# TensorE's products without a reader, taken out of an eight-core vision tower except in its first stages

## The chip, the cores and the metric

One Trainium2 chip, 8 cores, one launch. Each core computes 8 of the 64 images and writes its own part of the output. The time is what the device shows for the slowest core, in microseconds (us).

## The reference

A vision tower of four layers on 64 images. An image becomes 36 patches and two class tokens, so 38 tokens of 192 numbers, and runs through eight blocks with a normalisation ahead of each:

```python
h = h + _L0_attn_ref(_layernorm(h), ...)   # 12 heads, a mean over a table of 50257 rows as offset
h = h + _L0_ffn_ref(_layernorm(h), ...)    # a product with int8 weights
h = h + _L1_attn_ref(_layernorm(h), ...)   # 12 heads with rotary positions
h = h + _L1_ffn_ref(_layernorm(h), ...)    # 8 experts, the best 2 of each token
h = h + _L2_attn_ref(_layernorm(h), ...)   # state space, 384 channels by 16 states, a scan over 38 tokens
h = h + _L2_ffn_ref(_layernorm(h), ...)    # 8 experts with a capacity
h = h + _L3_attn_ref(_layernorm(h), ...)   # 8 heads in parts
h = h + _L3_ffn_ref(h, ...)                # attention and 8 experts, with normalisations of its own
```

Inputs, weights and output are float32; what leaves the tower is `h`.

## The kernel before, in words

Each core holds its 304 tokens in three tiles of 128, 128 and 48 rows by 192 columns. The stages run one after another, and each engine has a list of its own, written by hand, in which semaphores with counters say what an instruction waits for; `stage.end()` lines the engines up between stages. TensorE runs its list strictly in order: an instruction that waits holds all behind it.

The stages, with their times on core 4: patches and the first normalisation; the first attention with the table stream (67 MB by DMA, up to about 132 us); the offset stage; second normalisation and the int8 product (136 to 145); third normalisation and the first rotary attention, `Heads16` (145 to 184); fourth normalisation and the dense experts `experts[0]` (184 to 269); fifth normalisation and `StateSpace` (269 to 382), whose last part is a loop over 8 images by 3 groups of channels, in which VectorE scans (L2507); sixth normalisation and the sparse experts `experts[1]` (382 to 448); seventh and `Parts8`, called L3 (448 to 513); ninth and the second rotary attention, L3f (513 to 550); tenth and `experts[2]` (550 to the end). The expert stages run L1577 and L1611, ten products at a time, in turn, and TensorE is full in them.

`warm(n, b, first)` (L307 to L309) issues n products of a constant of 128 x 128 with one of 128 x 512 (x 256 where `first` is 256), in bfloat16, into bank b. Nothing reads them and nothing waits for them. They stand in TensorE's list ahead of instructions that wait for data of other engines:

- `ln_pe` (L312) issues `warmed` of them ahead of a normalisation's turning products (L323) and `after` of them behind. The normalisations 1, 2, 3, 4 and 10 have 8 ahead, 5 has 18, 6 has 14, 7 has 12, 9 has 24; 4, 9 and 10 have 4, 4 and 6 behind. VectorE's L294 writes the tiles that L323 waits for.
- `SSM_WARMED` (L162): 14 ahead of the input sums L2214, 4 ahead of L2219, three times 6 between the products that spread the queries (L2232) and the sums of squares (L2244), 4 ahead of L2253, 12 ahead of L2200, one in each of the 24 loops ahead of the driving products L2192, and 20 ahead of the output projection L2292.
- `WARMED["L1"]` and `WARMED["L3f"]` (L163): in a rotary attention 7 ahead of the first scores (L659), 8 ahead of the first turn (L680), 3 ahead of each of the three other turns, and 3 ahead of the last mix (L692). A turn makes the probabilities readable for a mix; ScalarE copies them in between (L851), and it copies each mix's result out (L836) before the next mix may begin.
- `WARMED["L3"]`: 12 ahead of the first scores (L1224), 3 ahead of the second, 8 behind the third, and 5 of 256 columns ahead of seven turns (L1245) in the loop of turns, scores and mixes (L1257).
- `WARMED["sparse"]`: 16 ahead of the choices' turn (L1806), 10 ahead of L1441, 4 ahead of the gathering products L1819. VectorE's routing steps stand between these.

That is 360 products. Left as they are: 20 in the patch stage, with a line of their own, 12 in the offset stage (L510), 5 in the int8 product (L2022) and 4 behind each router product (L1431), three times.

Of the kernel before, what the change touches and what calls it, by code (L numbers as in the profile page):

```python
# [37 lines left out]
BANKS = 8  # L38
# [120 lines left out]
Q_TURNS = ((0, 1, 2, 3), (4, 5), (6, 7))  # L159
CONV_ORDER = (0, 1, 2)  # L160

SSM_WARMED = (14, 4, 6, 4, 20, 12, 1)  # L162
WARMED = {"sparse": (16, 10, 4), "L3": (12, 3, 8, 5), "L1": (7, 0, 8, 3, 3), "L3f": (7, 0, 8, 3, 3)}  # L163
D_BANK = (4, 2)
OUTPUT_BANK = (7, 0, 1)
SPARSE_PAIRS = ((0, 1), (2,))
# [5 lines left out]
def build(nc, spec, t_in, out):  # L172
    with ExitStack() as ctx:
# [77 lines left out]
        def cnt(name, base=0):  # L251
            return counts[name].at(base)
# [54 lines left out]
        def warm(n, b, first=0):  # L307
            for _ in range(n):
                nc.tensor.matmul(bank[:, b, first:], constants[:, 0:P], constants[:, first:], start=True, stop=True)  # L309


        def ln_pe(pe, i, cuts=(KD, KD), warmed=8, after=0):  # L312
            warm(warmed, BANKS - 1)
            ready, turned, taken = cnt("normed_ready", TURNS[i] * TILES), cnt("turned", TURNS[i] * TPAIRS), cnt("xT_ready", TURNS[i] * TPAIRS)
            for j in range(TPAIRS):
                tiles = range(2 * j, min(2 * j + 2, TILES))
                if j >= BANKS:
                    pe.wait_ge(taken.sem, taken.done(j - BANKS))
                for t in tiles:
                    pe.wait_ge(ready.sem, ready.done(t))  # L320
                    for k, width in enumerate(cuts):
                        at = t * DIM + k * cuts[0]
                        last = nc.tensor.transpose(bank[0:width, j % BANKS, (2 * k + t % 2) * P:(2 * k + t % 2) * P + ROWS[t]],  # L323
                                                   staged[0:ROWS[t], at:at + width], ident[0:ROWS[t], 0:ROWS[t]])
                last.then_inc(turned.sem, 1)
            warm(after, BANKS - 1)


        probes = iter(range(PROBES))
# [219 lines left out]
        class Heads16:  # L549
            def __init__(self, i, name, rope):  # L550
# [22 lines left out]
                self.per_group = 8 if rope else 4  # L573
                self.pj, self.warmed = PJ_BASE[name], WARMED[name]
                self.g0, self.u0, self.o0 = BASES[name]
# [564 lines left out]
        class Parts8:  # L1140
# [63 lines left out]
            def pe(self, pe):  # L1204
# [7 lines left out]
                def scores(u, n):  # L1212
                    p, j = divmod(n, 3)
                    b, w = n % 2, 3 * u + n
                    if p == 0:
                        pe.wait_ge(first_keys["L3"], 1)
                    else:
                        pe.wait_ge(kbd.sem, kbd.done(u + p))
                    wait_apart(pe, shifted.sem, shifted.freed(w))
                    for img in range(2):  # L1220
                        at = (2 * p + img) * SEQ
                        for half, keys in enumerate(KEYS_OF[j]):
                            own = slice(half * KF, (half + 1) * KF)
                            last = nc.tensor.matmul(bank[img * SLOT:(img + 1) * SLOT, 2 * b + half, 0:NH3 * SEQ], self.qk[own, QUERY[j], at:at + SLOT],  # L1224
                                                    self.kbd[p % 2][own, img, keys].rearrange("p h t -> p (h t)"), start=True, stop=True)
                    last.then_inc(scored.sem, 1)
# [49 lines left out]
                def open_(g):  # L1276
                    u = g * PAIRS
                    warm(WARMED["L3"][0], 7)
                    scores(u, 0)
                    warm(WARMED["L3"][1], 7)  # L1280
                    scores(u, 1)
                    pe.wait_ge(copied.sem, copied.done(g))
                    values(u, 0)
                    scores(u, 2)
                    warm(WARMED["L3"][2], 7)


                def group(g):
                    u, units = g * PAIRS, 3 * PAIRS
                    for n in range(units):  # L1290
                        p, j = divmod(n, 3)
                        if n > 1 and j != 1:
                            warm(WARMED["L3"][3], 7, 256)
                        turn(3 * u + n, n % 2)
# [458 lines left out]
        class SparseExperts(Routing):  # L1753
# [43 lines left out]
            def pe(self, pe):  # L1797
# [3 lines left out]
                self.turn_logits(pe)  # L1801
                warm(WARMED["sparse"][0], 1)
                wait("routed", 0)
# [234 lines left out]
        class StateSpace:  # L2038
# [131 lines left out]
            def pe(self, pe):  # L2170
# [33 lines left out]
                for m in range(6):  # L2204
# [5 lines left out]
                    inc(last, "in_sum")  # L2210
                warm(SSM_WARMED[0], 7)
                for n, c in enumerate(CONV_ORDER):
                    wait("x_ready", n)
                    last = nc.tensor.matmul(bank[0:XP_COLS, 1, 0:GT], self.w_x[:, c, :], self.x[:, c, :], start=(n == 0), stop=(n == CI - 1))  # L2214
                inc(last, "low_sum")
                warm(SSM_WARMED[1], 7)
                wait("low_copied", 0)
# [20 lines left out]
                for c in range(CI):  # L2238
                    for pair in Q_TURNS[c]:
                        spread_q(pair)  # L2240
                    warm(SSM_WARMED[2], 0)
                    wait("dx_squared", c)
# [5 lines left out]
                turn_keys(0).then_inc(keys_turned, 1)  # L2248
                warm(SSM_WARMED[3], 0)

# [4 lines left out]
                inc(last, "factor_spread")  # L2255
                warm(SSM_WARMED[5], 0)
                wait("q_in", STATE // 2 - 1)
# [6 lines left out]
                wait("lists_in", 0)  # L2264
                warm(SSM_WARMED[6], 0)
                drive(0, 0).then_inc(first_driven, 1)
# [398 lines left out]
        def _(pe):  # L2665
# [4 lines left out]
            stage.end()  # L2670
            pe.wait_ge(load_resident, 16)
            ln_pe(pe, 1)
            stage.end()
            layer0.pe(pe)
            stage.end()
            wo_pe(pe)
            wte_pe(pe)
            stage.end()
            ln_pe(pe, 2)
            stage.end()  # L2680
            quant_pe(pe)
# [239 lines left out]
```

## Time and profile before

| | us |
|---|---|
| median of 3 runs | 648.13 |
| lowest, highest | 647.57, 651.41 |
| the profiled execution | 642.14 |
| its span on the slowest core (core 4) | 640.3 |
| its spans on the other cores | 631.3 to 639.3 |
| TensorE busy on core 4 | 523.5 (82%), 3297 products |
| VectorE, ScalarE, GpSimd busy | 440.5, 334.9, 122.3 |

The profile is of one execution, which took 642.14 us; the span runs from the first to the last instruction of a core. Busy times overlap, so a share of 82% bounds nothing by itself. `PEclk` is the clock that the chip granted to TensorE: 1.00 is 2.4 GHz and 0.50 is 1.2 GHz, and a stretch in between holds some of each.

### The profile page before, as it was taken

To read this page: it belongs to the slowest core of one execution; us is meant where nothing else is said; L and a number is where in the kernel's file an instruction comes from. 1 tells how busy PE (TensorE), PEld (TensorE's weight loads), DVE (VectorE), ACT (ScalarE), POOL (GpSimd) and SP (SyncE) were. 2 spreads that over 40 slices of the span, in tenths; PEclk is the share of its full clock that TensorE was granted. 3 is DMA by queue.
4 is the path that set the end of the run, shared out by engine and by line. 5 is a ranking of instruction groups with operands and counts; after the bars stand their busy time and mean duration, and the time that the engine had idled before them with its cause. 6 is when DMAs were issued, how large, how long until landed. Compare 5 with 4: busy or idle time off the path is not lost.

```text
span 640.3 us, 9091 instructions; the slowest of 8 cores (631.3 to 640.3 us)
## 1 busy us (share of the span) xinstructions
PE 523.5 (82%) x3297; PEld 399.9 (62%) x3297; DVE 440.5 (69%) x809; ACT 334.9 (52%) x693; POOL 122.3 (19%) x151
## 2 busy tenths in 40 slices
PE   5544685368998999898756688998999999989996
PEld 2312374135667999755445543897478857679995
DVE  1479857566757998744599975576586355589985
ACT  0765662513467776465465512554254434677861
POOL 0000000021600000126267722100363215000000
PEclk9857598759999999996877889899899999989999
DMA  8999999999200444400000000297000000004100
GB/s 243 331 344 337 339 339 346 350 320 335 87 2 2 173 173 173 172 2 1 0 1 0 2 1 1 80 330 280 1 2 3 1 2 1 1 11 183 67 1 15
DMA packets 9421, 80.80 MB, mean 126 GB/s; under 512 B 1281, under 2 KB 1826, under 8 KB 2466
## 3 DMA queue, kind: packets, MB, share of 16 engines
q1 hardware_dynamic: 9378, 80.23, 36.8%
q8 instruction: 26, 0.43, 0.3%
q14 instruction: 17, 0.14, 0.1%
HBM read 80.00 MB, written 0.23 MB: 125 GB/s over the span
## 4 chain that ended last, share of the span: by engine, by line
PE 55%; DVE 17%; DMA 13%; ACT 6%; issue 4%; DVEq 1%; POOL 1%; ACTq 1%; SPq 1%; PEldq 0%; POOLq 0%; PEld 0%
DMA slot<-in_wte 13%; PE bank L1611 9%; PE bank L309 9%; PE bank L1577 9%; DVE arena L2507 3%; PE bank L1257 3%; PE bank L703 2%; PE bank L692 2%; PE bank L1854 2%; PE bank L669 1%; DVE wte_parts L482 1%; PE bank L1850 1%; PE bank L1865 1%; DVE arena L2495 1%; PE bank L1245 1%
## 5 line engine op out<-in xcount | busy, mean ns | idle before, releaser
L309 PE MATMUL bank<-resident 128*128 128x512 bf16 (+1 forms) x389 | 105.0, 406 | 23.2 <-POOL rounded L2154 10.3
L309 PEld LDWEIGHTS bank<-resident 128*128 128x128 bf16 x389 | 37.3, 105 | 71.5 <-issue 17.9
L1611 PE MATMUL bank<-split_mem 128*128 128x304 f32 x480 | 74.2, 304 | 7.1 <-DVE split_mem L1732 3.9
L1577 PE MATMUL bank<-split_mem 128*128 128x304 f32 x480 | 75.6, 306 | 1.0 <-ACT wide L1654 1.0
L1611 PEld LDWEIGHTS bank<-split_mem 128*128 128x128 f32 x480 | 69.0, 189 | 8.2 <-issue 4.3
L1577 PEld LDWEIGHTS bank<-split_mem 128*128 128x128 f32 x480 | 69.9, 191 | 1.8 <-ACT wide L1654 1.5
L461 ACT ACTIVATE slot<-slot 128x896 f32<-128x896 f32 x45 | 42.2, 938 | 20.0 <-DMA slot<-in_wte 20.0
L482 DVE TENSOR_REDUCE wte_parts<-slot 128x3 f32<-128x2688 f32 x12 | 35.4, 2950 | 16.6 <-DMA slot<-in_wte 16.6
L1732 DVE TENSOR_TENSOR split_mem<-wide,split_mem 128x608 fp32r<-128x608 f32 x48 | 37.9, 789 | 9.9 <-ACT split_mem L1643 9.3
L2168 POOL TENSOR_TENSOR arena<-arena 128x608 f32<-128x608 f32 x24 | 35.7, 1489 | 23.5 <-DVE arena L2495 14.7
L2507 DVE TENSOR_TENSOR_SCAN arena<-arena,bank 128x304 f32<-128x304 f32 x48 | 35.0, 769 | 4.2 <-PE bank L2192 2.7
L1721 DVE TENSOR_TENSOR wide<-wide,bank 128x608 f32<-128x608 f32 x48 | 37.3, 778 | 0.0
L1654 ACT ACTIVATE wide<-bank,late 128x304 f32<-128x304 f32 x48 | 24.4, 514 | 15.6 <-PE bank L1577 13.6
L1654 ACT ACTIVATE wide<-bank,rest 128x304 f32<-128x304 f32 x48 | 24.0, 513 | 13.2 <-PE bank L1577 11.4
L1535 DVE TENSOR_TENSOR split_mem<-slot,split_mem 128x1536 fp32r<-128x1536 f32 x16 | 28.0, 1752 | 0.4
L1643 ACT ACTIVATE split_mem<-wide 128x608 fp32r<-128x608 f32 x32 | 22.6, 706 | 10.7 <-DVE wide L1721 10.6
L333 ACT ACT_TABLE_LOAD x17 | 21.8, 1283 | 11.9 <-DMA resident<-in_resident 11.5
L2389 ACT ACTIVATE arena<-bank 128x296 f32<-128x296 f32 x48 | 17.4, 416 | 20.1 <-PE bank L2200 20.0
L596 POOL MEMSET zT<- 1x304 f32 x2 | 0.7, 346 | 141.8 <-DVEq L2544 135.6
L1520 ACT ACTIVATE split_mem<-slot 128x1536 fp32r<-128x1536 f32 x16 | 23.7, 1482 | 0.8 <-DVEq L2544 0.7
L894 PE MATMUL bank<-arena 96*64 96x456 f32 x32 | 12.0, 895 | 14.1 <-DVE arena L980 9.6
L1542 DVE TENSOR_TENSOR split_mem<-slot,split_mem 128x384 fp32r<-128x384 f32 (+1 forms) x32 | 22.7, 748 | 0.0
(379 smaller groups left out, 1117.6 us busy)
## 6 DMA issues: line engine op xcount, KB each, us to landing
slot<-in_wte SPq DMA_DIRECT2D x27, 1344.0 KB, 17.4
slot<-in_experts SPq DMA_DIRECT2D x24, 1344.0 KB, 7.3
late<-in_late SPq DMA_DIRECT2D x1, 3360.0 KB, 27.7
late<-in_wo SPq DMA_DIRECT2D x1, 1728.0 KB, 18.3
slot<-in_wte SPq DMA_DIRECT2D x3, 448.0 KB, 9.7
rest<-in_rest SPq DMA_DIRECT2D x1, 1281.0 KB, 12.2
arena<-in_patches SPq DMA_DIRECT2D x1, 912.0 KB
arena<-in_w_emb SPq DMA_DIRECT2D x1, 576.0 KB
```

The source lines that it names most:

```text
L309: nc.tensor.matmul(bank[:, b, first:], constants[:, 0:P], constants[:, first:], start=True, stop=True)
L461: last = nc.scalar.activation(x[:, self.j, :], x[:, self.j, :], ACT.Copy, accum_out=wte_parts[:, self.j, self.c:self.c + 1])
L482: nc.vector.tensor_reduce(wte_parts[:, :, c:c + 1], table_chunk(c), AX_X, ALU.add).then_inc(slot_freed[c % SLOTS], 1)
L1520: nc.scalar.activation(self.w1_high[e % 2].bitcast(F32R), self.raw(e)[0], ACT.Copy).then_inc(cnt("w1_high").sem, 1)
L1535: nc.vector.tensor_tensor(self.w1_low[e % 2].bitcast(F32R), self.raw(e)[0], self.w1_high[e % 2], ALU.subtract).then_inc(low.sem, 1)
L1577: last = nc.tensor.matmul(bank[:, n % 4, 0:TOKENS], r32(w), r32(x), start=(i == 0), stop=(i == len(pairs) - 1))
L1611: last = nc.tensor.matmul(bank[:, y, 0:TOKENS], r32(w2[:, f, own:own + P]), r32(x), start=(e == 0 and f == 0 and i in (0, 3)), stop=(e == ...
L1654: nc.scalar.activation(self.hid[e % 2][:, f, :], bank[:, n % 4, 0:TOKENS], ACT.Gelu, bias=self.b1[:, n:n + 1]).then_inc(self.h_ready.sem, 1)
L1721: product = V.tensor_tensor(self.hid[b][:, part], self.hid[b][:, part], gate, ALU.mult)
L1732: V.tensor_tensor(self.hid_low[b][:, part].bitcast(F32R), self.hid[b][:, part], self.hid_high[b][:, part], ALU.subtract).then_inc(self.hid ...
L2168: nc.gpsimd.tensor_tensor(self.weighed[n % 2].rearrange("p (t n) -> p n t", n=STATE), st, self.qb[:, :, img * SEQ:(img + 1) * SEQ], ALU.mu ...
L2507: last = V.tensor_tensor_scan(self.state[n % STATES][:, half * GT:(half + 1) * GT], self.decay[b][:, half * GT:(half + 1) * GT], bank[:, 2 ...
```

## The change

The two tables of counts become zero, and `ln_pe` loses its two calls. The arguments that its callers pass (`warmed=18` and so on) stay and have no effect any more. Waits, buffers, data and all other instructions are the same.

```diff
--- before.py
+++ after.py
@@ -159,8 +159,8 @@
 Q_TURNS = ((0, 1, 2, 3), (4, 5), (6, 7))
 CONV_ORDER = (0, 1, 2)
 
-SSM_WARMED = (14, 4, 6, 4, 20, 12, 1)
-WARMED = {"sparse": (16, 10, 4), "L3": (12, 3, 8, 5), "L1": (7, 0, 8, 3, 3), "L3f": (7, 0, 8, 3, 3)}
+SSM_WARMED = (0, 0, 0, 0, 0, 0, 0)
+WARMED = {"sparse": (0, 0, 0), "L3": (0, 0, 0, 0), "L1": (0, 0, 0, 0, 0), "L3f": (0, 0, 0, 0, 0)}
 D_BANK = (4, 2)
 OUTPUT_BANK = (7, 0, 1)
 SPARSE_PAIRS = ((0, 1), (2,))
@@ -310,7 +310,6 @@
 
 
         def ln_pe(pe, i, cuts=(KD, KD), warmed=8, after=0):
-            warm(warmed, BANKS - 1)
             ready, turned, taken = cnt("normed_ready", TURNS[i] * TILES), cnt("turned", TURNS[i] * TPAIRS), cnt("xT_ready", TURNS[i] * TPAIRS)
             for j in range(TPAIRS):
                 tiles = range(2 * j, min(2 * j + 2, TILES))
@@ -323,7 +322,6 @@
                         last = nc.tensor.transpose(bank[0:width, j % BANKS, (2 * k + t % 2) * P:(2 * k + t % 2) * P + ROWS[t]],
                                                    staged[0:ROWS[t], at:at + width], ident[0:ROWS[t], 0:ROWS[t]])
                 last.then_inc(turned.sem, 1)
-            warm(after, BANKS - 1)
 
 
         probes = iter(range(PROBES))
```

## Rows read from the trace of the kernel before

**Rows 1.** The page: granted clock in 40 slices, the chain by line, costliest group

```profile
PEclk9857598759999999996877889899899999989999
...
DMA slot<-in_wte 13%; PE bank L1611 9%; PE bank L309 9%; PE bank L1577 9%; DVE arena L2507 3%; PE bank L1257 3%; PE bank L703 2%; PE bank L692 2%; PE bank L1854 2%; PE bank L669 1%; DVE wte_parts L482 1%; PE bank L1850 1%; PE bank L1865 1%; DVE arena L2495 1%; PE bank L1245 1%
...
L309 PE MATMUL bank<-resident 128*128 128x512 bf16 (+1 forms) x389 | 105.0, 406 | 23.2 <-POOL rounded L2154 10.3
```

**Rows 2.** Spans and granted clock, by die

```profile
die 0 (median of its cores): 633.9 us, clock 0.909
...
die 1 (median of its cores): 638.2 us, clock 0.903
```

**Rows 3.** Stretches of core 4: us, busy us of each engine, PEclk, DMA share, GB/s

```profile
565.00:571.00 6.00, 3.57 (x21) 2.81 (x22) 5.48 (x8) 4.20 (x7) 0.00 (x0) 1.00 0.00 0
...
571.40:574.80 3.40, 3.40 (x16) 3.40 (x15) 2.56 (x5) 2.97 (x5) 0.00 (x0) 0.50 0.00 0
```

**Rows 4.** L703 on core 4, then core 0 (stretches); L2292 likewise (timeline)

```profile
149.50:158.10 8.60, 8.43 (x32) 5.01 (x32) 1.00 1.02 340
...
151.50:161.80 10.30, 10.12 (x32) 5.87 (x32) 0.83 1.01 344
...
376.81 5.57 PE L2292 MATMUL bank<-late,zT 128*128 128x192 f32 x18 [2.27 <-DVE zT L2521]
...
374.64 3.98 PE L2292 MATMUL bank<-late,zT 128*128 128x192 f32 x18 [0.75 <-DVE zT L2521]
```

**Rows 5.** First rotary attention on core 4: all instructions, L309 alone, ScalarE copy

```profile
172.00:182.00 10.00, 9.94 (x94) 8.34 (x93) 2.09 (x5) 4.46 (x11) 1.90 (x2) 1.00 0.01 2
...
172.00:182.00 10.00, 3.46 (x13) 1.15 (x12) 1.00 0.01 2
...
175.06 0.53 ACT L836 ACTIVATE zT<-bank,rest 96x76 f32<-96x76 f32 x2 [0.71 <-PE bank L692]
```

**Rows 6.** Timeline of core 4: VectorE, then TensorE, in the state space

```profile
282.17 0.47 DVE L2436 TENSOR_TENSOR wide<-arena 128x304 f32<-128x304 f32 x1 [0.24 <-ACT arena L2336]
...
283.80 1.70 PE L2214 MATMUL bank<-wide,late 128*80 128x304 f32 x6
```

**Rows 7.** L309 alone from 291.5 us to the first scan, core 4

```profile
291.50:316.10 24.60, 13.29 (x35) 3.89 (x35) 0.65 0.00 0
```

**Rows 8.** Timeline up to the first scan: core 4, and the last two of core 5

```profile
297.37 1.25 ACT L2362 ACTIVATE arena<-bank 128x608 f32<-128x608 f32 x2 [1.59 <-PE bank L2232]
...
289.14 5.88 DVE L2453 RECIPROCAL wide<-wide 128x304 f32<-128x304 f32 x3
...
305.91 0.16 DVE L2457 COPY norms<-bank 128x3 f32<-128x3 f32 x1 [9.91 <-PE bank L2244]
...
316.05 1.46 DVE L2507 TENSOR_TENSOR_SCAN arena<-arena,bank 128x304 f32<-128x304 f32 x2 [2.66 <-PE bank L2192]
...
292.73 5.88 DVE L2453 RECIPROCAL wide<-wide 128x304 f32<-128x304 f32 x3
...
313.48 1.46 DVE L2507 TENSOR_TENSOR_SCAN arena<-arena,bank 128x304 f32<-128x304 f32 x2 [1.86 <-PE bank L2192]
```

**Rows 9.** A stretch of the scan's loop on core 4

```profile
336.00:352.00 16.00, 10.75 (x50) 8.68 (x51) 15.66 (x24) 8.48 (x28) 12.27 (x10) 0.71 0.00 0
```

**Rows 10.** Sparse experts' routing on core 4: all instructions, then L309 alone

```profile
382.00:400.30 18.30, 15.24 (x78) 7.04 (x77) 11.38 (x42) 4.31 (x10) 4.43 (x8) 1.00 0.00 1
...
382.00:400.30 18.30, 11.19 (x48) 4.55 (x48) 1.00 0.00 1
```

**Rows 11.** L3 on core 4: timeline of one group, and the stage

```profile
473.43 0.72 PE L309 MATMUL bank<-resident 128*128 128x256 bf16 x5
...
473.99 0.82 PE L1245 MATMUL bank<-resident,arena 128*114 128x128 f32 x6
...
475.41 1.59 PE L1257 MATMUL bank<-arena 114*64 114x38 f32 x24
...
461.00:509.00 48.00, 47.94 (x538) 36.98 (x535) 29.49 (x49) 21.76 (x39) 21.55 (x18) 1.00 0.01 2
```

## The prediction

> **What bounds the kernel now.** I began with the page's clock strip, the chain that ended last and the costliest groups [rows 1]. The reader sees three things. The strip is low in the first quarter, then stays at 9 until the nineteenth slice (from 288 us), where it falls to 6 and comes back over seven slices, and it hardly falls later. The chain is first DMA (13%, the table's stream), then mostly TensorE's lines. And L309, the products that nobody reads, stands in the chain with 9%, as much as either product of the dense experts, and on TensorE with 105 us. So the products to be removed do two things: they take time on the chain, and they keep TensorE busy where its own work is thin. Next I read the spans by die [rows 2]: the typical core takes about 636 us (the mean of 633.9 and 638.2), the slowest 640.3, 4.3 more. Last I read every stage's timeline with one question: does the last L309 product end before or after the data that the next real product waits for? And what would the clock do without it?
>
> **What the clock does when TensorE thins out.** [rows 3]: from 565 to 571 us TensorE was busy for 3.57 of 6 us, at the full level (2.4 GHz, granted 1.00). From 571.4 to 574.8 it was busy all the time, at 0.50, the lower level (1.2 GHz). So the clock fell behind a thin stretch, and the stream that came next paid. What that costs [rows 4]: the 32 products of L703 took 8.43 us on core 4 at 1.00 and 10.12 on core 0, where 0.83 was granted in the mean: 1.69. L2292's 18 took 5.57 us on core 4 at the low level and 3.98 on core 0: 1.59. A drop that lasts twice as long would cost 3.4. I take 2.2, between one and two and nearer one, as both pairs show single ones.
>
> **The change part by part.** 360 of 389 products go; no wait, no buffer and no queue changes. All sums are on core 4.
>
> 1. Up to 132 us the chain is the DMA stream of the table [rows 1]: the 8 products of the first normalisation cost and save nothing. If that cover were gone, they would cost at most their busy time, 8 x 0.4 us.
>
> 2. Six dense streams lose the products that kept the clock up ahead of them: L703 (twice: third normalisation and the last attention), L1577 at the start of the first and of the third expert stage, L2208 and L1271. Before each, TensorE waits for a normalisation with nothing else to do. 6 x 2.2 = +13.2. Bounds: 0 (the clock holds) and 6 x 3.4 = 20.4.
>
> 3. Turning and mixing in the two rotary attentions (172 to 182 us is the first). TensorE is busy for 9.94 of 10 us, of which L309 takes 3.46 [rows 5]; and without them each mix would next wait for ScalarE's copy of the one before (L836, 0.53), so I get 2.0 saved at the full clock, not 3.46. But what is left is some 80 products with few columns, and the stage is where the clock would fall: two low stretches of the length of [rows 3] (3.4 us) would do half of 6.8 us of work, +3.4. Minus 2.0 saved, +1.4; I take +1.2 each, so +2.4 in both. Bounds: -2.0 each at the full clock, +4.5 each if all that is left doubles. Behind this work the next late is the attention's projection, which waits on ScalarE's copies as it does now.
>
> 4. Products that end after their data. The clearest: L2214 starts at 283.80 when the 14 L309 end, while its last input was written by 282.64 (L2436, 282.17 + 0.47) [rows 6]: 1.1 us. In eight more places the same reading gives 0.2 to 0.7 each, 3.7 in all (the second, fifth and seventh normalisation, once before the first scores of each rotary attention, once in the state space's small products, twice in the start of L3), 4.8 together. In the stretch from 284 to 289 the small products now at full speed fall to half: +1.0. Sum -3.8; bounds -4.8 and -1.
>
> 5. State space before its scan. Here the clock is low already, and the products only cost: from 291.5 to 316.1 us, 35 of them, 13.29 us, granted 0.65 [rows 7]. Not all of it is gained, since other things are late next. ScalarE's last pair of copies starts at 297.37, held by the products of L2232 [rows 8]; without L309 I place it near 295.8, its square at 297.5, the last two groups of L2232 and L2244 behind it, and the sum that VectorE awaits (L2457, now 305.91) at 299.0: -6.9. Behind it the 4 before L2253 go (-1.1) and of the 12 before the driving product 1.9, as a list that VectorE writes behind L2253 is then late. From this I take off 1.3 for products that would now run at the low clock: -8.6. From VectorE's first reciprocal to its first scan is 26.9 us on core 4 (289.14 to 316.05) and 20.8 on core 5 (292.73 to 313.48), which kept most of its clock; all cores would come to 18.3. So core 5 gains only 2.5.
>
> 6. The scan's 24 loops: each carries one L309 product. VectorE is busy for 15.66 of 16 us [rows 9], so nothing is gained or lost as long as TensorE, at 10.75 of 16 with a granted 0.71, stays behind it. If it did not, the 5 us of slack are the cover. Behind the loop, the 20 products before L2292 cover a wait; that group is at the low clock on core 4 now, so 0 there and +1.6 on most others [rows 4].
>
> 7. Sparse experts' routing: from 382 to 400.3 us TensorE is busy for 15.24 us, 11.19 of it L309 [rows 10]. The 4.05 left, in pieces between VectorE's routing steps, would run at half speed, and each piece is on the chain: +4.0. Bounds: 0 and +6 with L1819, which follows.
>
> 8. L3. The start loses the cover before the scores, one drop: +2.2. Then seven groups of 5 shorter products go, one before each turn (of 256 columns; 0.72 us busy, 0.56 between the end of the product before and the turn's first, 473.43 to 473.99 [rows 11]): -3.9, as each turn's data was ready well before. Over the stage TensorE is busy for 47.94 of 48 us [rows 11], so this is a gain on the path if the clock stays.
>
> Sum on core 4: +13.2 + 2.4 - 3.8 - 8.6 + 4.0 + 2.2 - 3.9 = +5.5. On core 5 the fifth point is -2.5 instead of -8.6: +11.6. Cores 0, 1 and 2 stand as core 5, with 1.6 more in point 6 and 1.7 less on core 0 (its L703 is low already); 3, 7 and 6 lie between. The mean over the eight is +10.4. With the slowest still 4.3 above the typical core, the profiled execution goes from 642.14 to 652.5. The median of the runs shown is 648.13, 5.99 above this execution; the same distance gives 658.5.
>
> On what takes the clock down, the Trainium skill, "TensorE: Matmul & The Clock Gate", section "Why this matters for your kernels", names idle gaps between bursts of products. The drop of [rows 3] followed a stretch with work all through it and short waits between, so the trace shows a fall that this rule would not count. By the rule the stages above, whose waits are short too, would keep the clock, and the sum would be that of the first rival.
>
> **The rivals.** (a) The clock holds without the products (the other side). Then only the gains are left: 2.0 twice (point 3), 4.8, 8.6, 3.9, which is 21.3 on core 4, 15.2 on core 5, 17.4 in the mean: 642.1 - 17.4 + 6.0 = 630.7 us. It decides whether the clock stays at 1.00 after 186, 272, 385, 461, 520 and 555 us. For it speaks that waits there are only 1 to 3 us once the products go. Against: [rows 3], and that from 291.5 to 316.1 us the clock was low even with 13.29 us of L309 in it [rows 7].
>
> (b) Fewer or shorter drops: six at 1.7 (-3.0 against my sum), the mixes stay at full clock (-6.4), routing loses one stretch (-2.2), L3's start none (-2.2), the small products none (-1.0): 14.8 less, 643.7 us, within the noise of the measurement.
>
> (c) The clock falls in L3 and stays low through the loop: 47.94 busy minus 3.9, mostly narrow products, at half speed; a third to two thirds of it low is +15 to +30. 674 to 688 us, at its middle 681. It decides at the first turns, from 467 to 474 us.
>
> (d) That nothing happens because the products are not on the chain is excluded by [rows 1].
>
> **How the numbers follow.** The forecast 0.55, (a) 0.09, (b) 0.19, (c) 0.17. The forecast's own range, from the bounds of points 2, 3 and 7, is 650 to 668. The range 642 to 682 leaves out (a), the upper part of (c) and the lowest of (b), some 0.2 together. About 1% (6.5 us) is what a measurement of this kernel can tell from no change. Faster by over that: (a), 0.09. Within: (b) and the lower part of the forecast, 0.19 + 0.06 = 0.25. Slower: 0.66.
>
> **What would show it right or wrong.** In the changed kernel's profile: a granted clock below 1 in 148 to 158, 172 to 196, 272 to 282, 382 to 400 and 555 to 565 us (points 2, 3, 7); L703's 32 products above 10 us on core 4; the first scan 18.3 us behind the first reciprocal on every core; VectorE still above 15.5 of 16 us in the scan's loop; L3's turns starting right behind the product before, with 1.59 us for the 24 mixing products of L1257 as now [rows 11]. Wrong would be: the strip at 9 through these stages (rival a), or L1257's 24 above 2.5 us through the loop (rival c), or a lower busy share of VectorE in the scan's loop, which has no place in my sum.

## The result, and the profile after

The changed kernel takes 665.02 us (median of 4 runs, 662.84 to 666.92); the kernel before, beside it, 647.85 (640.89 to 651.41). The ratio is 1.030, with a 95% interval from 1.021 to 1.039: slower by 3.0%. Forecast were 658.5 us, which is 1.016 of the 648.13 shown, and a range from 642 to 682. So the direction and the cause that was named hold; the measured time lies in the range, but the forecast ratio lies below the interval. In some executions of every kernel here, pairs of cores are held between the clock's two levels for part of the time (in the profiled one cores 2 and 3, granted 0.81 from 94 to 104, from 160 to 172 and from 232 to 245 us, and 2 is the slowest with 663.4 us), so stages are compared by the median over the eight cores, a ratio with an interval leaves out the executions in which one die is over 1% slower than the other, and the medians in us count all.

The lines of the page that answer to [rows 1], and the dies that answer to [rows 2] (line numbers behind L313 are one or two smaller in the changed kernel: L703 is L701, L2292 is L2290):

```profile
PEclk9757686656756789977566665899679959599999
...
DMA slot<-in_wte 13%; PE bank L1575 10%; PE bank L1609 9%; DVE arena L2505 4%; PE bank L701 3%; PE bank L372 2%; PE bank L690 2%; PE bank L1255 2%; DVE arena L2493 2%; PE bank L1852 2%; DVE wte_parts L480 1%; PE bank L1848 1%; ACT slot L459 1%; PE bank L1863 1%; PE bank L1243 1%
```

```profile
die 0 (median of its cores): 658.5 us, clock 0.775
...
die 1 (median of its cores): 658.7 us, clock 0.780
```

The clock's strip is no longer at 9 between the stages: on the slowest core it goes to 5 to 7 over the eight slices from 282 us on, and to 5 or 6 in three places behind them. L309 is gone from the head of the chain, and the first products of the experts (L1575), the scan (L2505) and the attention's projections (L701, L372) hold larger shares. The typical core went from 636 to 658.6 us, so 22.6 us more. Rows are of cores 4, 5 and 0.

Where the time went, stage by stage. Each number is the time from the start of the first instruction of one line to that of the other in the timelines, the median of the eight cores; the first row and L3's go to the end of the last product. Lines are those of the kernel before.

| from, to | before | after | difference |
|---|---|---|---|
| the 32 products of L703, third normalisation's | 8.4 | 11.25 | +2.85 |
| first attention: first mix (L692) to projection (L374) | 8.35 | 11.55 | +3.2 |
| projection to second products of the experts (L1611) | 22.4 | 25.8 | +3.4 |
| first reciprocal (L2453) to first scan (L2507) | 22.15 | 18.9 | -3.25 |
| the scan's loop | 56.6 | 56.4 | -0.2 |
| output projection (L2292) to gathering (L1819) | 22.05 | 28.1 | +6.05 |
| L1819 to L1850 | 5.45 | 7.2 | +1.75 |
| end of the sparse experts to L3's first scores (L1224) | 12.6 | 15.6 | +3.0 |
| L3: first turn (L1245) to last mix | 41.5 | 41.15 | -0.35 |
| from there to the last attention's L703 | 12.0 | 13.2 | +1.2 |
| L703 to the projection of the last attention | 27.2 | 28.1 | +0.9 |
| from there to the third routing | 11.6 | 15.35 | +3.75 |

The dense parts of the second and third expert stages (41.1 and 76.1 us) are the same in both. The differences add up to 22.3 us; the small pieces between these rows changed by 0.7 us at most each (medians of pieces do not add up exactly).

The lines of after that answer to [rows 4]: L701 on core 4, then on core 0 (stretch; us; TensorE and its weight loads busy; clock; DMA), and the timeline of core 4 for the turns of the fifth normalisation, the output projection and two of the routing's pieces ([rows 10]):

```profile
148.50:158.90 10.40, 10.40 (x32) 6.04 (x32) 0.80 1.00 345
...
147.90:159.00 11.10, 11.05 (x32) 6.41 (x32) 0.76 1.00 343
```

```profile
278.84 1.38 PE L322 MATMUL bank<-resident,staged 128*96 128x128 f32 x6 [3.35 <-POOLq L2542]
...
374.96 6.87 PE L2290 MATMUL bank<-late,zT 128*128 128x192 f32 x18 [6.82 <-DVE zT L2519]
...
395.77 1.44 PE L1804 MATMUL bank<-resident,sparse_mem 128*8 128x128 f32 x6 [4.14 <-DVEq L1941]
...
400.33 1.45 PE L1439 MATMUL bank<-resident,logits_T 128*128 128x8 f32 x6 [3.11 <-DVE logits_T L1949]
```

L701's 32 products took 10.40 us at a granted 0.80 on core 4 (8.43 before), 11.05 at 0.76 on core 0. L2290 took 6.87, where [rows 4] has 5.57 in one low stretch and 3.98 without. Each of the two routing pieces takes 1.44 or 1.45 us (0.82 and 0.83 before), and the wait of TensorE before it is VectorE's step (3.11 and 4.14 us). Ahead of the turns of the third and the six later normalisations TensorE waited for 2.5 to 5.66 us on core 4.

Stretches of core 4 after the change, all engines; columns as in [rows 3]:

```profile
176.50:196.90 20.40, 16.03 (x69) 11.72 (x70) 8.58 (x22) 9.65 (x20) 1.15 (x2) 0.50 0.01 1
...
336.00:352.00 16.00, 12.13 (x50) 9.90 (x50) 16.00 (x24) 9.23 (x30) 12.27 (x10) 0.61 0.00 0
...
384.70:408.60 23.90, 14.35 (x47) 9.12 (x48) 10.91 (x31) 4.20 (x12) 6.04 (x10) 0.50 0.00 0
...
466.60:480.20 13.60, 12.81 (x59) 8.61 (x60) 9.17 (x15) 4.37 (x8) 8.14 (x7) 0.50 0.01 1
...
480.30:514.80 34.50, 34.38 (x430) 28.16 (x428) 20.68 (x34) 17.24 (x31) 13.30 (x12) 1.00 0.01 2
...
555.30:569.00 13.70, 9.51 (x32) 5.59 (x33) 8.65 (x22) 8.56 (x14) 1.15 (x2) 0.50 0.01 1
```

The reader is to see the granted clock, the third number from the end: 20 us of the first attention's end and the expert stage's start at 0.50, 24 us of the routing at 0.50, 13.6 us in L3 at 0.50 and then 1.00 for the rest of the loop, 13.7 at the start of the third expert stage at 0.50. In the scan's loop ([rows 9]) VectorE is busy for all 16 us at a clock of 0.61.

Mixes, answering to [rows 5], and L3's group, answering to [rows 11], on core 4:

```profile
178.55 2.75 PE L690 MATMUL bank<-arena 114*96 114x38 f32 x16
...
184.57 4.35 PE L372 MATMUL bank<-rest,zT 97*128 97x192 f32 x12
```

```profile
482.62 0.87 PE L1243 MATMUL bank<-resident,arena 128*114 128x128 f32 x6
...
484.09 1.59 PE L1255 MATMUL bank<-arena 114*64 114x38 f32 x24
```

A mix took 2.75 us and the projection 4.35, where the timelines of before have 1.47 and 2.49. In L3 behind 480 us the turn comes right behind the mix and the mix takes 1.59 us as before: 2.99 us a group instead of 3.5.

State space, answering to [rows 8]: VectorE of core 4, then the last two lines of core 5:

```profile
295.53 5.88 DVE L2451 RECIPROCAL wide<-wide 128x304 f32<-128x304 f32 x3
...
305.80 0.16 DVE L2455 COPY norms<-bank 128x3 f32<-128x3 f32 x1 [3.40 <-PE bank L2242]
...
314.42 1.47 DVE L2505 TENSOR_TENSOR_SCAN arena<-arena,bank 128x304 f32<-128x304 f32 x2 [1.54 <-PE bank L2190]
...
303.45 5.88 DVE L2451 RECIPROCAL wide<-wide 128x304 f32<-128x304 f32 x3
...
322.33 1.46 DVE L2505 TENSOR_TENSOR_SCAN arena<-arena,bank 128x304 f32<-128x304 f32 x2 [1.54 <-PE bank L2190]
```

18.9 us from the first reciprocal to the first scan on both (26.9 and 20.8 before). The wait for L2242's sum is 3.40 us, where it was 9.91.

### The profile page after: what moved, and what is told of

Read it like the earlier page. It is cut to its first block, busy times and chain, and to the rows that moved or that the text cites. A ratio compares the mean times of both kernels' runs of the same rounds, so it can differ in the third digit from the quotient of the medians.

```text
span 663.4 us, 8367 instructions; the slowest of 8 cores (651.9 to 663.4 us)
## 1 busy us (share of the span) xinstructions
PE 501.1 (76%) x2933; PEld 404.1 (61%) x2937; DVE 439.9 (66%) x809; ACT 335.3 (51%) x693; POOL 122.1 (18%) x151
## 4 chain that ended last, share of the span: by engine, by line
PE 51%; DVE 19%; DMA 13%; ACT 6%; issue 6%; POOL 2%; DVEq 1%; SPq 1%; ACTq 1%; POOLq 0%
DMA slot<-in_wte 13%; PE bank L1575 10%; PE bank L1609 9%; DVE arena L2505 4%; PE bank L701 3%; PE bank L372 2%; PE bank L690 2%; PE bank L1255 2%; DVE arena L2493 2%; PE bank L1852 2%; DVE wte_parts L480 1%; PE bank L1848 1%; ACT slot L459 1%; PE bank L1863 1%; PE bank L1243 1%
## 5 line engine op out<-in xcount | busy, mean ns | idle before, releaser
L1609 PE MATMUL bank<-split_mem 128*128 128x304 f32 x480 | 77.1, 312 | 6.3 <-DVE split_mem L1730 3.7
L1575 PE MATMUL bank<-split_mem 128*128 128x304 f32 x480 | 78.7, 314 | 0.9 <-ACT wide L1652 0.9
L1609 PEld LDWEIGHTS bank<-split_mem 128*128 128x128 f32 x480 | 72.0, 198 | 7.3 <-issue 4.2
L1575 PEld LDWEIGHTS bank<-split_mem 128*128 128x128 f32 x480 | 73.0, 201 | 2.1 <-ACT wide L1652 1.4
L322 PE MATMUL bank<-resident,staged 128*96 128x128 f32 (+5 forms) x54 | 12.1, 367 | 36.1 <-DVE staged L294 32.7
L2505 DVE TENSOR_TENSOR_SCAN arena<-arena,bank 128x304 f32<-128x304 f32 x48 | 35.0, 770 | 3.1 <-PE bank L2190 1.5
L322 PEld LDWEIGHTS bank<-resident,staged 128*96 128x96 f32 (+5 forms) x54 | 7.2, 172 | 43.4 <-issue 26.9
L1652 ACT ACTIVATE wide<-bank,late 128x304 f32<-128x304 f32 x48 | 24.4, 514 | 16.3 <-PE bank L1575 14.1
L2190 PE MATMUL bank<-rounded 114*128 114x304 f32 x48 | 19.3, 500 | 15.1 <-POOL rounded L2152 10.9
L1533 DVE TENSOR_TENSOR split_mem<-slot,split_mem 128x1536 fp32r<-128x1536 f32 x16 | 28.1, 1753 | 1.3 <-ACT split_mem L1518 0.9
L1641 ACT ACTIVATE split_mem<-wide 128x608 fp32r<-128x608 f32 x32 | 22.6, 705 | 8.5 <-DVE wide L1719 8.5
L337 ACT ACTIVATE newton<-mean_var,eps 128x3 f32<-128x3 f32 x11 | 3.2, 295 | 42.3 <-DVE mean_var L287 42.3
## 6 DMA issues: line engine op xcount, KB each, us to landing
rest<-in_rest SPq DMA_DIRECT2D x1, 1281.0 KB, 13.6
```

Source lines behind the costliest of these rows:

```text
L1533: nc.vector.tensor_tensor(self.w1_low[e % 2].bitcast(F32R), self.raw(e)[0], self.w1_high[e % 2], ALU.subtract).then_inc(low.sem, 1)
L1575: last = nc.tensor.matmul(bank[:, n % 4, 0:TOKENS], r32(w), r32(x), start=(i == 0), stop=(i == len(pairs) - 1))
L1609: last = nc.tensor.matmul(bank[:, y, 0:TOKENS], r32(w2[:, f, own:own + P]), r32(x), start=(e == 0 and f == 0 and i in (0, 3)), stop=(e == ...
L1641: nc.scalar.activation(self.hid_high[e % 2][:, part].bitcast(F32R), self.hid[e % 2][:, part], ACT.Copy).then_inc(self.hid_rounded.sem, 1)
L1652: nc.scalar.activation(self.hid[e % 2][:, f, :], bank[:, n % 4, 0:TOKENS], ACT.Gelu, bias=self.b1[:, n:n + 1]).then_inc(self.h_ready.sem, 1)
L2505: last = V.tensor_tensor_scan(self.state[n % STATES][:, half * GT:(half + 1) * GT], self.decay[b][:, half * GT:(half + 1) * GT], bank[:, 2 ...
```

## The experiments

Twelve runs, each against the kernel before. Times scatter by some per cent even from one execution to the next of the same kernel, so most verdicts rest on the stages: away from the places that a run changes, most of their times repeat within 0.1 us from core to core and from run to run.

**The products before the scan, alone.**

```diff
-SSM_WARMED = (14, 4, 6, 4, 20, 12, 1)
+SSM_WARMED = (14, 0, 0, 0, 20, 0, 0)
```

> Only the products without a reader between the state space's input sums and the end of its scan go (SSM_WARMED = (14, 0, 0, 0, 20, 0, 0)); all others stay. Theory: here they only lie on the path, because TensorE has the low clock with them too. From the first reciprocal (L2453) to the first scan (L2507) it takes 18.9 us on every core, as in the changed kernel, where it took 20.7 to 26.9 before; the scan's loop stays at 56 to 57 us, since VectorE fills it; behind the loop nothing changes, as the 20 products ahead of the output projection stay. Gain 2 to 8 us by core, on the slowest 3 to 6: ratio 0.990 to 0.996. Rival: the clock falls further in the loop without its products and the driving products hold VectorE up: loop at 60 us or more, ratio 1.00 or above.

Measured: 648.81 us median beside 652.29; no interval came of it. Core 6's VectorE, and a stretch of its scan loop:

```profile
290.20 5.88 DVE L2453 RECIPROCAL wide<-wide 128x304 f32<-128x304 f32 x3
...
309.18 1.47 DVE L2507 TENSOR_TENSOR_SCAN arena<-arena,bank 128x304 f32<-128x304 f32 x2 [1.54 <-PE bank L2192]
...
332.00:348.00 16.00, 12.99 (x51) 10.83 (x50) 16.00 (x24) 9.75 (x32) 12.15 (x10) 0.50 0.00 0
```

19.0 us from reciprocal to scan (18.8 to 19.0 on seven cores, 18.6 on the last; before, 20.8 to 26.9). In the loop the clock was 0.50 all the time and VectorE was busy for 16.00 of 16 us; the loop took 56.35. So the theory holds in the stages, and the loop loses nothing without its products: TensorE may run at half speed there.

**L3's loop, alone.**

```diff
-WARMED = {"sparse": (16, 10, 4), "L3": (12, 3, 8, 5), "L1": (7, 0, 8, 3, 3), "L3f": (7, 0, 8, 3, 3)}
+WARMED = {"sparse": (16, 10, 4), "L3": (12, 3, 8, 0), "L1": (7, 0, 8, 3, 3), "L3f": (7, 0, 8, 3, 3)}
```

> Only the seven groups of 5 products ahead of L3's turns go (L3: (12, 3, 8, 0)); the 23 at the start of L3 stay. Theory: the loop's own products are dense enough to keep the clock, and the changed kernel lost the gain only by the low stretch that it brought along from L3's start. Then the loop from the first turn to the last mix takes 37.6 us at a granted clock of 1.00, where it was 41.5 before and 41.1 in the changed kernel; ratio 0.993 to 0.995 (3.9 us). Rival, the prediction's third: the clock falls in the loop when these products are missing, and the loop takes 41 us or more; ratio 1.00 or above.

Measured: 648.56 us beside 652.29, ratio 0.999 (0.989 to 1.008), which decides nothing. The loop on core 4, from first turn to end of the last mix:

```profile
462.40:500.40 38.00, 37.89 (x457) 30.96 (x457) 24.17 (x41) 19.32 (x34) 17.84 (x15) 1.00 0.01 2
```

38.0 to 38.1 us on every core instead of 41.5, at 1.00 throughout: 3.4 gained, not 3.9. The rival falls for this kernel: the loop's own products keep the clock when it is full at their start.

**The sparse experts' routing, alone.**

```diff
-WARMED = {"sparse": (16, 10, 4), "L3": (12, 3, 8, 5), "L1": (7, 0, 8, 3, 3), "L3f": (7, 0, 8, 3, 3)}
+WARMED = {"sparse": (0, 0, 0), "L3": (12, 3, 8, 5), "L1": (7, 0, 8, 3, 3), "L3f": (7, 0, 8, 3, 3)}
...
-            ln_pe(pe, 6, cuts=(KA, KB), warmed=14)
+            ln_pe(pe, 6, cuts=(KA, KB), warmed=0)
```

> Only the products ahead of the sixth normalisation (14) and in the sparse experts' routing (16, 10, 4) go; all others stay, also the 20 ahead of the output projection. Theory: TensorE falls to the low clock between VectorE's routing steps, each of its short pieces takes twice as long, and the gathering products (L1819) begin at the low clock. From the output projection (L2292) to L1819 it takes 26 to 27 us (22.0 before, 28.1 in the changed kernel, where the projection itself was slower too), and from L1819 to L1850 7.2 (5.4 before): 6 us, ratio 1.008 to 1.011. By the prediction's own term 4.0, ratio 1.006. Rival: the routing is VectorE's and the pieces are hidden by it, under 2 us, ratio below 1.003.

Measured: 657.34 us beside 652.29, ratio 1.019 (0.980 to 1.058), which decides nothing. Core 0, three stretches of the routing and of L1819:

```profile
380.70:387.50 6.80, 5.52 (x16) 2.23 (x17) 1.11 (x5) 2.36 (x7) 3.92 (x7) 0.50 0.00 0
...
390.90:399.60 8.70, 2.89 (x13) 1.99 (x13) 5.65 (x16) 0.00 (x0) 0.02 (x1) 0.50 0.00 0
...
399.60:404.60 5.00, 5.00 (x15) 3.79 (x16) 2.89 (x3) 0.92 (x2) 1.59 (x2) 0.50 0.00 0
```

The clock is at 0.50 in two stretches of the routing and again under L1819. L2292 to L1819 took 25.3 us, +3.3, and L1819 to L1850 7.0, +1.5: together 4.8, between my 4.0 and the theory's 6. The rival (hidden by VectorE) falls. What the changed kernel lost beyond this, 2.75 us before L1819, fits the output projection itself (6.87 us instead of 3.98), whose 20 products stay here; no run takes them out alone.

**Both attentions' turns and mixes, alone.**

```diff
-WARMED = {"sparse": (16, 10, 4), "L3": (12, 3, 8, 5), "L1": (7, 0, 8, 3, 3), "L3f": (7, 0, 8, 3, 3)}
+WARMED = {"sparse": (16, 10, 4), "L3": (12, 3, 8, 5), "L1": (7, 0, 0, 0, 0), "L3f": (7, 0, 0, 0, 0)}
```

> Only the products ahead of the turns and the last mix of the two rotary attentions go (L1 and L3f: (7, 0, 0, 0, 0)); all others stay. The prediction's term: the clock falls in this thin work, and the stretch from the first mix to the projection (8.35 us before) becomes 9.6 us or more in both attentions; 11.5 in the first one of the changed kernel. Rival: the clock holds through the mixes when the stage before them was dense, and only the gain is left: the first mix begins 1 to 1.5 us sooner behind the first scores and the stretch from it to the projection takes 7.3 to 7.8 us at a granted clock of 1.00, some 2 us gained in each.

Measured: 651.6 us beside 652.6, ratio 0.994 (0.985 to 1.003). Core 7, two stretches of the first attention and one of the last:

```profile
174.80:178.80 4.00, 3.35 (x39) 3.23 (x38) 1.74 (x5) 2.20 (x5) 1.86 (x2) 1.00 0.00 0
...
178.90:192.50 13.60, 12.89 (x56) 9.57 (x55) 3.52 (x15) 6.39 (x12) 1.15 (x2) 0.50 0.01 1
...
530.00:543.00 13.00, 11.80 (x108) 9.60 (x106) 5.34 (x12) 6.58 (x19) 4.61 (x6) 1.00 0.01 1
```

The two attentions run the same instructions and went different ways. In the first, the first mix began 1.2 us sooner, but the clock fell behind it and stayed at 0.50 for 13.6 us: first mix to projection 10.85 us (+2.5), and +2.0 to the router products. In the last, it stayed at 1.00 up to the projection: from L703 25.0 us on seven cores (26.2 on one), 2.2 gained. But behind it four cores took 12.6 to 14.1 us to the third routing instead of 11.6, so there the fall only came later. Neither theory held for both.

**The normalisations, alone.**

```diff
         def ln_pe(pe, i, cuts=(KD, KD), warmed=8, after=0):
-            warm(warmed, BANKS - 1)
...
-            warm(after, BANKS - 1)
```

> Only the products of the normalisations go (the two calls in ln_pe); those inside the attentions, the sparse routing and the state space stay. The prediction's term: six dense streams begin at the low clock and lose 2.2 us each, +13.2, less 1.5 for products that end after their data; by stage: the first attention's projections (L703) 10.4 to 11 us instead of 8.4, from the projection to the second products of the first expert stage 24.5 instead of 22.4, from L1271 to the first scores 9.0 instead of 6.8; ratio 1.015 to 1.02. Rival (b): one low stretch each, 1.7 or less, or none where other products follow soon, +4 to +8 us in all, ratio 1.006 to 1.012.

Measured: 670.74 us beside 652.6, ratio 1.033 (1.023 to 1.044). So taking out 122 of the 360 products costs about as much as the whole change. Core 4, TensorE from the fifth normalisation on, then VectorE's first reciprocal and first scan:

```profile
279.26 0.84 PE L322 MATMUL bank<-resident,staged 128*96 128x128 f32 x6 [3.35 <-POOLq L2542]
...
280.74 9.50 PE L2206 MATMUL bank<-xT,late 96*128 96x304 f32 x28 [0.64 <-ACTq L2542]
...
293.10 1.70 PE L2212 MATMUL bank<-wide,late 128*80 128x304 f32 x6
...
298.43 5.88 DVE L2451 RECIPROCAL wide<-wide 128x304 f32<-128x304 f32 x3
...
325.26 1.46 DVE L2505 TENSOR_TENSOR_SCAN arena<-arena,bank 128x304 f32<-128x304 f32 x2 [2.58 <-PE bank L2190]
```

TensorE was idle for 3.35 us before the turns; L2206 began 0.6 us behind them and took 9.50 us instead of 6.42, and L2212 began at 293.10. By stage: L703 11.55 (+3.15), router products to routing 6.35 (+2.25), L2208 to L2214 12.25 (+2.95), L2292 to L1819 24.2 (+2.15), L1271 to the scores 9.25 (+2.45), L703 to the projection in the last attention 29.1 (+1.9), from there to the third routing 13.8 (+2.2). Seven places (the prediction's six, and the sixth normalisation, which stands in its point 7), 1.9 to 3.15 each, 2.4 in the mean; my term was 2.2. And one that I had not seen: reciprocal to scan 26.7 to 27.5 us on seven cores (in the execution of before two of the eight had 26.9, the others 20.8 to 23.3). The products before the scan are kept here, and on core 4 the granted clock, back at 1.00 from 291 to 300 us, was 0.53 from 300 to 312; why the low stretch is longer than on most cores of before is not shown.

**L3, start and loop.**

```diff
-WARMED = {"sparse": (16, 10, 4), "L3": (12, 3, 8, 5), "L1": (7, 0, 8, 3, 3), "L3f": (7, 0, 8, 3, 3)}
+WARMED = {"sparse": (16, 10, 4), "L3": (0, 0, 0, 0), "L1": (7, 0, 8, 3, 3), "L3f": (7, 0, 8, 3, 3)}
```

> Only L3's products go (L3: (0, 0, 0, 0)); the normalisation ahead of it keeps its 12. It asks who took the gain of the loop in the changed kernel. Theory: the 23 products at L3's start hold the clock over the waits before the first turns; without them the clock falls there and the loop begins at the low level, so that it takes 40 to 41.5 us (38.05 without the loop's products alone, 41.4 before, 41.1 in the changed kernel). Rival: the fall of the changed kernel came with the normalisation and the slow L1271 ahead of L3; then the loop takes 38 us here, and the stage is 4 us shorter than before.

Measured: 651.87 us beside 652.6, ratio 0.999 (0.990 to 1.008). The loop on core 0, and its beginning on core 4:

```profile
467.70:505.70 38.00, 37.88 (x457) 30.91 (x457) 24.55 (x41) 19.23 (x34) 17.87 (x15) 1.00 0.01 2
...
474.10:479.20 5.10, 5.10 (x22) 3.81 (x23) 3.90 (x6) 2.20 (x3) 3.45 (x3) 0.50 0.00 0
```

Four cores took 38.0 us, at 1.00 throughout on core 0, and four 40.4 to 41.9, with a low stretch at the beginning (5.1 us on core 4). Both answers occur in one execution. The start's products matter on half of the cores.

**All but the normalisations.**

```diff
-SSM_WARMED = (14, 4, 6, 4, 20, 12, 1)
-WARMED = {"sparse": (16, 10, 4), "L3": (12, 3, 8, 5), "L1": (7, 0, 8, 3, 3), "L3f": (7, 0, 8, 3, 3)}
+SSM_WARMED = (0, 0, 0, 0, 0, 0, 0)
+WARMED = {"sparse": (0, 0, 0), "L3": (0, 0, 0, 0), "L1": (0, 0, 0, 0, 0), "L3f": (0, 0, 0, 0, 0)}
```

> The complement of the run with only the normalisations' products removed: those stay, with their counts, and all others of the change go (both tables at zero). Theory: the normalisations' products carry the loss of the change, and what the others gain and lose cancels: first reciprocal to first scan 18.9 us (20.7 to 26.9 before), L2292 to L1819 25 to 28 (22.0), L1819 to L1850 7 (5.4), the first attention's mixes 10.8 to 11.5 (8.35), L3's loop 38 to 41 (41.4), the last attention 25.0 (27.2), L703, L1271 and both expert stages' starts as before: -3 to +6 us in all, ratio 0.995 to 1.008. Rival: the loss comes from every place in proportion to its products, so about two thirds of it here (252 of 360 products): ratio 1.015 to 1.025.

(The products removed here are 238, not 252.) Measured: 652.33 us beside 644.66, ratio 1.011 (1.002 to 1.021): between theory (up to 1.008) and rival (from 1.015), with an interval that reaches into both. L3's loop on core 0, and the input projection on core 6:

```profile
462.20:481.80 19.60, 19.60 (x120) 14.29 (x121) 9.13 (x16) 6.86 (x11) 9.46 (x8) 0.50 0.01 2
...
481.80:509.10 27.30, 27.19 (x340) 22.93 (x338) 15.03 (x26) 12.77 (x23) 8.41 (x7) 1.00 0.01 2
...
286.20 6.42 PE L2208 MATMUL bank<-xT,late 96*128 96x304 f32 x28 [0.63 <-ACTq L2544]
...
292.98 2.13 PE L2214 MATMUL bank<-wide,late 128*80 128x304 f32 x6 [0.36 <-DVE wide L2436]
```

Two things were new. L3's loop took 46.9 to 47.0 us on four cores, with 19.6 us at 0.50 on core 0 although TensorE was busy without a gap; this is rival (c) of the prediction, here in part (9 us of its 15 to 30); why the low stretch lasted longer than in the changed kernel is not shown. And from L2208 to L2214 it took 6.8 us instead of 9.3: the 14 products ahead of the input sums cost 2.5 us, not the 1.1 that I had read. Behind them 0.6 to 1.3 us are given back.

**Put together.** The first two edits, before the scan and in L3's loop, in one kernel, three times:

> The first two of these runs in one kernel: the state space's products from its input sums to its scan's end and the ones in L3's loop go, all others stay. Theory: the two gains lie in different stages and add up, 3 to 6 and 3.9 us: ratio 0.984 to 0.990, and faster than both kernels of this study. Rival: one of the two gains is not there (see the two runs), ratio 0.993 to 1.00.

> The kernel without the products of the state space (input sums to the scan's end) and without those of L3's loop, once more, for its time against the kernel before. By the stages of its first run: 1.9 to 8.1 us less from the first reciprocal to the first scan, 3.4 less in L3's loop: ratio 0.986 to 0.993. Rival: the chip gives it back elsewhere, ratio 0.997 or above.

> The kernel without the state space's products (input sums to the scan's end) and without those of L3's loop, a third time, beside the next one on the same chip: 1.9 to 8.1 us and 3.4 us less, ratio 0.978 to 0.992. Rival: the earlier ratio came from the chip of that run, and it is 0.995 or above.

Measured: 644.24 us beside 652.29 (ratio 0.977, 0.947 to 1.008), 645.24 beside 652.6 (0.976, 0.968 to 0.983), 645.39 beside 651.76 (no interval). In all three, reciprocal to scan takes 18.5 to 19.0 us on every core and L3's loop 38.0 to 38.1. This kernel is faster than both of the study, by 1.0% to 1.2% in the medians. The 0.976 says too much: it sets three executions of 633.88 to 635.27 us against seven of the kernel before, of which five took 650.45 to 653.28. Against the two quickest of these, 643.78 and 645.25, it would be 0.985, and the quickest executions of the other two runs give 0.985 and 0.987 in the same way. Some of the gain is given back ahead of L1271: 7.4 us from the end of the sparse experts, median of the second run, instead of 5.8. Core 1 of that run, where it is 8.1 us:

```profile
444.68 5.30 PE L309 MATMUL bank<-resident 128*128 128x512 bf16 x12 [1.00 <-DVEq L2544]
```

The clock is 0.50 there from 445.7 to 449.7 us. The 12 products that this kernel keeps ahead of the seventh normalisation's turns take 5.30 us, and the turns start behind them without waiting for data. On core 0 it stayed at 1.00, and the stretch is 5.8 us; why it falls on some cores only is not shown.

A third edit, the last attention's mixes, on top:

```diff
-WARMED = {... "L3f": (7, 0, 8, 3, 3)}
+WARMED = {... "L3f": (7, 0, 0, 0, 0)}
```

> The kernel without the products of the state space (input sums to the scan's end) and of L3's loop, and also without those ahead of the turns and the last mix of the last attention (L3f: (7, 0, 0, 0, 0)); the first attention keeps its own. Theory: in L3f the clock holds, as it did when both attentions' went; the stretch from L703 to the projection takes 25.0 us (27.2 before), and the third expert stage begins at the full clock on most cores: 1 to 2 us less than without this step, ratio 0.970 to 0.980 against the kernel before. Rival: the start of the third expert stage pays it back (up to 2.5 us on the core where the clock falls there), ratio 0.977 or above.

Measured: 638.31 us beside 644.66, ratio 0.994 (0.990 to 0.998). The last mix and the projection on core 1, then on core 0:

```profile
534.08 1.52 PE L692 MATMUL bank<-arena 114*96 114x38 f32 x16 [0.53 <-ACT zT L836]
...
535.43 2.33 PE L374 MATMUL bank<-late,zT 97*128 97x192 f32 x12
...
532.75 2.75 PE L692 MATMUL bank<-arena 114*96 114x38 f32 x16 [0.53 <-ACT zT L836]
...
535.30 4.35 PE L374 MATMUL bank<-late,zT 97*128 97x192 f32 x12
```

On four cores the clock held (mix 1.52, L703 to projection 25.0 us), on four it fell (2.75 and 27.5, and 14.1 instead of 11.6 to the routing). The slowest core has the second kind, and the ratio is no better than without the step, so the step isn't worth taking; the rival is the better account.

A fourth, the 14 ahead of the input sums, on top of the first two:

```diff
-SSM_WARMED = (14, 0, 0, 0, 20, 0, 0)
+SSM_WARMED = (0, 0, 0, 0, 20, 0, 0)
```

> The same, and the 14 products ahead of the input sums (L2214) go too: SSM_WARMED = (0, 0, 0, 0, 20, 0, 0). In the run that kept only the normalisations' products the stretch from L2208 to L2214 took 6.8 us instead of 9.3, and the one behind it, to the first reciprocal, 6.6 instead of 5.3 on most cores. Theory: 1.2 us less than the kernel beside it, as the clock falls behind L2208 but what follows is short; ratio 0.976 to 0.990 against the kernel before. Rival: the fall is carried further, and the two are equal within 0.3%.

Measured: 644.75 us beside 651.76 and 645.39 for the kernel without this step; no interval. Core 6:

```profile
275.93 6.42 PE L2208 MATMUL bank<-xT,late 96*128 96x304 f32 x28 [0.63 <-ACTq L2544]
...
282.70 2.13 PE L2214 MATMUL bank<-wide,late 128*80 128x304 f32 x6 [0.36 <-DVE wide L2436]
...
282.16 1.17 DVE L2436 TENSOR_TENSOR wide<-arena 128x304 f32<-128x304 f32 x2
...
283.56 0.47 DVE L2436 TENSOR_TENSOR wide<-arena 128x304 f32<-128x304 f32 x1 [0.24 <-ACT arena L2336]
```

L2214 begins 6.8 us behind L2208 on every core, and the stretch to the first reciprocal takes 6.0 us in the median (6.7 on two cores) instead of 5.3: 1.8 us gained by the stages, in the medians of the runs 0.6. The last two lines, of VectorE, show why it is more than the 1.1 that I had read: L2214's products take three inputs, which VectorE writes one after another. The last is written 8.1 us behind the start of L2208 (283.56 + 0.47 less 275.93), as in the kernel before (8.12), but L2214 begins at 282.70, right behind the first, and does the others as they come.

## Why the prediction was right in direction and short in size

- **Point 2, the dense streams.** The mechanism is right: each of the six places was entered at the low clock, and the granted clock fell in all five stretches that I had named. The price was 1.9 to 3.15 us (2.4 in the mean of the run with the normalisations alone), as against 2.2; in the whole change the first and third expert stage's starts, measured from the attention's projection on, lost 3.4 and 3.75, where they lost 2.2 each with the mixes' products kept: the projection itself was at the low clock already, from the mixes before.
- **Point 3, the mixes.** +1.2 in each was wrong in both: +3.2 in the first up to the projection and more behind it. In the last, first mix to projection stayed as it was (8.25 us in the median, 8.15 before), 2.6 us were gained between the end of L703 and the first mix, and the whole stretch with its slow L703 is +0.9. So the first came near the bound of +4.5 and the last near the gain of 2.0.
- **Point 4.** The 14 ahead of L2214 were worth 2.5 at its start and 2.1 at its end, not 1.1: I read the time of its last input, which is the same with and without them (8.1 us behind the start of L2208), where its products begin with the first of three inputs, and in the two runs without them L2214 begins 6.8 us behind that start. In the changed kernel this and the slow L2206 cancel (L2208 to L2214 9.3 and 9.2).
- **Point 5.** 18.3 us forecast from reciprocal to scan, 18.9 measured, on every core; -8.0 on core 4 (-8.6 forecast) and -1.9 on core 5 (-2.5). The sum that VectorE awaits (L2457) came 10.3 us behind the reciprocal on core 4 instead of 16.8: -6.5 where -6.9 was forecast.
- **Point 6.** Right in the loop, with the cover that was named. The output projection lost 2.9 on most cores (6.87 against 3.98), not 1.6: it ran at the low clock nearly from end to end (0.54 granted on core 4, which lost 1.3 where 0 was forecast).
- **Point 7.** +4.0 with a bound of 6; measured 4.8 alone, and +7.8 in the change with the output projection's share.
- **Point 8 is the step that failed.** It took 3.9 us from L3's loop at the full clock, while the same point let the clock fall at L3's start; the loop then ran at 0.50 up to 480 us, and that took back 3.05 of the 3.4 that it gains with the start's products kept. I priced the fall and the gain as if they did not touch. Of the 12 us by which the mean over the cores is short (+22.6 measured, +10.4 forecast), this is 3.5; the rest lies in the main in points 2, 3, 6 and 7, each with too small a price.
- **The time itself** came nearer than the sum: 5.99 us were added because the profiled execution of before was one of its quickest, while that of after (665.21) is at its median. That hid a part of the error, by luck.
- **The rivals.** (a) falls: the clock did not hold in any of the six places, and the waits there, put at 1 to 3 us, were 2.5 to 5.66. (b) falls too: the drops cost 2.4 in the mean and not 1.7, and the first mixes and L3's start did lose their clock. (c) is real but not in this kernel's loop as a whole; it took 9 us on four cores of the kernel that keeps the normalisations' products. On what takes the clock down, the Trainium skill, "TensorE: Matmul & The Clock Gate", section "Why this matters for your kernels", names idle gaps between bursts; the trace agrees ahead of the normalisations' turns (3.35 us idle ahead of the fifth, whose six turns then took 1.38 us, and 0.84 at the full clock), and it shows falls besides where TensorE had work nearly all the time (3.35 of 4.0 us busy in the first attention, then 13.6 us at 0.50).

## What to carry to other kernels

Products that nobody reads are worth their place ahead of a dense stream, where TensorE would else wait for another engine: 122 of them were worth 3.3% here, in a kernel that kept the others. Where the clock is low with them too, or the engine behind is the bound, or a loop keeps the clock that it starts with, they only cost; taking out 38 before the scan, 24 in its loop and 35 in L3's gave 1.0% to 1.5%. When it is asked whether such products end after the data, the data to look at is the first input that the next product needs, not the last. A fall of the clock isn't local: what it costs is paid in the stages behind it too, so the terms of such a change must not be summed as if each began at the full clock.

## What the runs showed that I had not expected

- One list of instructions, two outcomes: the last attention without its products held the clock on four cores and lost it on four in the same execution (25.0 and 27.5 us); L3's loop without its products took 38.0 to 41.9 us in one run and 40.5 to 47.0 in another.
- A busy TensorE can stay at the low level: 19.60 of 19.6 us busy at 0.50 in L3's loop.
- Half the clock cost the scan's loop nothing at all: 56.35 us at 0.50, with VectorE busy for 16.00 of 16 us, and 56.6 at the 0.71 of [rows 9].
